# Row maxima and exponentials over two PSUM banks in one instruction

## The chip, the core and the metric

The kernel runs on one core of a Trainium2 chip. Five engines work side by side on it: TensorE (PE in the profile, with its weight loads listed as PEld), VectorE (DVE), ScalarE (ACT), GpSimd (POOL) and SyncE (SP, which here only issues transfers). They are ordered among themselves by semaphores alone. The metric is the device time of one launch in microseconds; lower is better.

## What is computed

One macaron block on x of 16 batches x 512 tokens x 256 channels. Cut to what matters:

```python
x = x + 0.5 * ffn(layernorm(x))
x = x + attn(layernorm(x))
x = x + 0.5 * ffn(layernorm(x))

def attn(x):                      # 16 heads of 16 channels
    q, k, v = rope(x @ Wq + bq), rope(x @ Wk + bk), x @ Wv + bv
    scores = einsum('bhqd,bhkd->bhqk', q, k) / 4
    return (softmax(scores) @ v) @ W0 + b0

def ffn(x):                       # x: b t d
    base = x @ W_base + b_base
    h = relu(x @ W_enc[n] + b_enc[n])            # 8 encoders
    recon = h @ W_dec[n] + b_dec[n]
    adp = connected_idx[argmin_n mean((recon - x)**2)]
    return base + relu(x @ W_down[adp] + b_down[adp]) @ W_up[adp] + b_up[adp]
```

The softmax is where this case lies. Per batch and head, the 512 x 512 scores are computed twice: once for the maximum of each row, and once, with that maximum subtracted inside the product, for the exponential.

## The kernel before

**Slots.** A batch's attention goes through 24 slots of two halves each (the function schedule, L107 to L222). Every engine walks the same list and takes the steps that are its own, so the order on each engine is written out by hand. In a half slot the attention steps come first and one or more "dense" steps behind them: pieces of the two feed-forward layers of the batches before and after, and of the projections of the next batch. The dense steps are what fills TensorE between the attention steps.

**First scores, s1** (slots 0 to 15, one head per slot). In a half slot TensorE makes two matmuls of 512 columns (L490), one into each of the two PSUM banks of bank1. VectorE takes the maximum over each bank's 512 columns (L826) into one column of mx. After four heads, L832 and L834 split the sixteen maxima into two bf16 parts, TensorE transposes them (L531), ScalarE copies them out (L733), and SyncE writes them as two more rows of the stacked queries (L465).

**Second scores, s2** (slots 5 to 20). In a half slot TensorE makes two matmuls of 512 columns (L500) into the two banks of bank2, and ScalarE takes the exponential of each bank (L718) into pr. With four heads done, **pv** (L512) multiplies the values by pr; it stands in the second half of a slot, one slot behind its s2. After every fourth pv, ScalarE copies the result out (L727).

**Signals.** Each L490 matmul raises s1_full by one and each L826 raises mx_done by one. The matmul into a bank waits for the maximum taken from that bank two matmuls ago (L489), and likewise for s2_full, ex_done and L499. TensorE waits in order: a matmul that waits holds back everything behind it on TensorE.

**Other names.** L559 are the encoder products (copied out by L772 on ScalarE), L576 and L581 the products for the reconstruction loss (reduced by L878 on VectorE), L543 transposes (copied out three times by L759 to L761 on ScalarE), L617 the base product, L633 the projections of queries and keys (L786 on ScalarE).

Of the kernel before, what the change touches and what calls it, by code (L numbers as in the profile page):

```python
# [25 lines left out]
ALU = mybir.AluOpType  # L26
# [225 lines left out]
def macaron(nc, x_in, Wq, bq, Wk, bk, Wv, bv, W0, b0, W_base, b_base, W_enc, b_enc, W_dec, b_dec, W_down, b_down,  # L252
            W_up, b_up, connected_idx, const, out):
    with ExitStack() as ctx:
# [131 lines left out]
        s1_full = sig("s1_full", H * T)  # L386
        mx_done = sig("mx_done", H * T)
# [4 lines left out]
        s2_full = sig("s2_full", H * T)  # L392
        ex_done = sig("ex_done", H * T)
# [24 lines left out]
        def _(sp):  # L418
# [49 lines left out]
            def stack_up(b, k):  # L468

                sp.wait_ge(*lo_done.at(b, k))  # L470
                sp.wait_ge(*ex_done.at(b - 2, H * T - 1))
# [10 lines left out]
        def _(pe):  # L482
            def s1(b, hd, half):

                if half == 0 and hd % 8 == 0:
                    pe.wait_ge(*stacked[2 * (hd // 8)].at(b, 0))
                    pe.wait_ge(*stacked[2 * (hd // 8) + 1].at(b, 0))
                for t in range(2 * half, 2 * half + 2):
                    pe.wait_ge(*mx_done.at(b, T * hd + t - 2))  # L489
                    pe.matmul(bank1[:, t % 2, :], stack[b.odd][0][0:KB, hd, 128 * t:128 * t + 128],  # L490
                              stack[b.odd][1][0:KB, hd, :], start=True, stop=True).then_inc(s1_full.sem, 1)

            def s2(b, n, half):

                g, t = divmod(n, T)
                if half == 0 and t == 0:
                    pe.wait_ge(*mq_done[g % 2].at(b, g // 2))
                for a in range(2 * half, 2 * half + 2):
                    pe.wait_ge(*ex_done.at(b, 4 * n + a - 2))  # L499
                    pe.matmul(bank2[:, a % 2, :], stack[b.odd][1][:, 4 * g + a, 128 * t:128 * t + 128],  # L500
                              stack[b.odd][0][:, 4 * g + a, :], start=True, stop=True).then_inc(s2_full.sem, 1)

            def pv(b, n):
# [6 lines left out]
                pe.wait_ge(*ex_done.at(b, 4 * n + 3))  # L510
# [196 lines left out]
        def _(act):  # L707
# [4 lines left out]
            def s2(b, n, half):  # L712
# [3 lines left out]
                for a in range(2 * half, 2 * half + 2):  # L716
                    act.wait_ge(*s2_full.at(b, 4 * n + a))
                    act.activation(pr[:, n % 2, a, :], bank2[:, a % 2, :], ACT.Exp, scale=SCALE).then_inc(ex_done.sem, 1)  # L718
# [92 lines left out]
        def _(dve):  # L811
# [9 lines left out]
            def s1(b, hd, half):  # L821

                for t in range(2 * half, 2 * half + 2):
                    e = T * (hd % 4) + t
                    dve.wait_ge(*s1_full.at(b, T * hd + t))
                    dve.tensor_reduce(mx[:, hd // 4 % 2, e:e + 1], bank1[:, t % 2, :], AX.X, ALU.max).then_inc(mx_done.sem, 1)  # L826
# [305 lines left out]
```

## Time and profile before

| | before |
|---|---|
| time, median of 3 runs | 2124.84 us (2119.77 to 2125.92) |
| span of the profiled execution, first to last instruction | 2119.2 us |
| TensorE busy | 1931.8 us, 91% |
| VectorE busy | 1267.6 us, 60% |
| ScalarE busy | 969.5 us, 46% |
| GpSimd busy | 516.1 us, 24% |

The profiled execution has no other time of its own on record than its span; the median of the runs is 5.6 us above it. The span holds a start of about 110 us, sixteen batches of some 120 us, and an end of about 90 us in which the last batch's second feed-forward layer runs alone. The batch that is read closely below has its s1 steps from 725.5 us and its s2 steps from 750.6 to 828 us; slot s of it is the one in which L490 works on head s. Matmuls are pipelined, so the time from one start to the next is what counts, not the length of one.

### The profile page before, as it was taken

The numbers are of one execution on the slowest core, as the hardware profiler recorded it, in microseconds if no ns is written. First come the engines' busy times: TensorE is split into PE (matmuls) and PEld (weight loads), VectorE is DVE, ScalarE is ACT, GpSimd is POOL, SyncE is SP. The second block draws the span as 40 slices with busy tenths as digits, with TensorE's granted clock in tenths as the row PEclk, the third lists the DMA queues.
The fourth block names the chain that finished last, engine by engine and source line by source line (L and its number), as shares of the span: only waits on it lengthen the run. The fifth ranks groups of instructions, "written<-read, shape, count | busy, mean of one in ns | idle before, by whom it ended". The sixth has DMA issues, their size and how long they took to land.

```text
span 2119.2 us, 34227 instructions
## 1 busy us (share of the span) xinstructions
PE 1931.8 (91%) x11304; PEld 1070.6 (51%) x11304; DVE 1267.6 (60%) x2802; ACT 969.5 (46%) x1953; POOL 516.1 (24%) x664
## 2 busy tenths in 40 slices
PE   2769899999989999999989999899999999999886
PEld 1543545555454555546455554545555464545344
DVE  6257566666656665566656666566655666665630
ACT  0125455454535455354545545354553545454431
POOL 3131313141221314122131413214141221313101
PEclk9879999999999999999999999999999999999897
DMA  3040405032040503104050321404031040504100
GB/s 101 11 90 11 90 11 100 2 65 46 24 88 11 100 12 69 33 19 93 11 101 2 71 40 28 84 11 100 12 70 32 19 93 11 100 2 85 16 11 10
DMA packets 96276, 100.03 MB, mean 47 GB/s; under 512 B 19539, under 2 KB 87764, under 8 KB 95957
## 3 DMA queue, kind: packets, MB, share of 16 engines
q1 hardware_dynamic: 95990, 97.66, 22.1%
q8 instruction: 99, 1.62, 0.3%
q14 instruction: 91, 0.75, 0.1%
q10 hardware_dynamic: 96, 0.00, 0.0%
HBM read 63.54 MB, written 33.55 MB: 46 GB/s over the span
## 4 chain that ended last, share of the span: by engine, by line
PE 76%; DVE 7%; issue 6%; ACT 4%; POOL 4%; DMA 2%; SPq 1%; POOLq 0%; ACTq 0%; DVEq 0%
PE ps L576 11%; PE ps L559 10%; PE ps L500 10%; PE ps L512 10%; PE ps L490 9%; PE ps L581 4%; PE ps L617 4%; PE ps L620 2%; PE ps L633 2%; PE ps L678 2%; PE ps L644 2%; PE ps L556 2%; PE ps L543 2%; ACT pr L718 2%; DVE xn L857 2%
## 5 line engine op out<-in xcount | busy, mean ns | idle before, releaser
L826 DVE TENSOR_REDUCE mx<-ps 128x1 f32<-128x512 f32 x1024 | 658.7, 686 | 335.4 <-PE ps L490 331.9
L718 ACT ACTIVATE pr<-ps 128x512 f32<-128x512 f32 x1024 | 556.4, 599 | 332.7 <-PE ps L500 332.6
L490 PE MATMUL ps<-stack 96*128 96x512 bf16 x1024 | 318.9, 388 | 34.9 <-issue 24.8
L500 PE MATMUL ps<-stack 98*128 98x512 bf16 x1024 | 321.3, 386 | 16.8 <-ACT pr L718 8.3
L576 PE MATMUL ps<-xn,h 128*128 128x257 f32 x1024 | 278.6, 394 | 6.7 <-ACT h L772 5.0
L512 PE MATMUL ps<-pr,va 128*32 128x512 f32 x2048 | 274.3, 608 | 4.7 <-ACT pr L718 4.7
L772 ACT ACTIVATE h<-ps 128x512 f32<-128x512 f32 x128 | 76.5, 598 | 318.7 <-PE ps L559 318.7
L576 PEld LDWEIGHTS ps<-xn,h 128*128 128x128 f32 x1024 | 182.5, 190 | 70.3 <-ACT h L772 13.2
L878 DVE CUSTOM_DVE_ANT_0 ps<-ps,gram_w 128x321 f32<-128x321 f32 x128 | 64.1, 500 | 203.0 <-PE ps L581 203.0
L500 PEld LDWEIGHTS ps<-stack 98*128 98x128 bf16 x1024 | 71.2, 100 | 214.7 <-ACT pr L718 151.4
L1023 POOL TENSOR_SCALAR rs<-mv 128x4 f32<-128x4 f32 x48 | 11.2, 234 | 684.0 <-DVE mv L846 684.0
L490 PEld LDWEIGHTS ps<-stack 96*128 96x128 bf16 x1024 | 93.3, 99 | 153.0 <-DVE mx L826 36.6
L1052 POOL TENSOR_TENSOR qb<-qb,cst 128x512 f32<-128x512 f32 x64 | 91.6, 1431 | 144.9 <-DVE qs L930 144.9
L581 PEld LDWEIGHTS ps<-h 128*64 128x64 f32 x2048 | 80.3, 136 | 85.3 <-issue 85.3
L559 PE MATMUL ps<-w_eh,xh 128*128 128x512 f32 x256 | 117.8, 460 | 0.0
L581 PE MATMUL ps<-h 128*64 128x64 f32 x2048 | 115.7, 234 | 0.0
L559 PE MATMUL ps<-w_el,xh 128*128 128x512 f32 x256 | 103.5, 404 | 0.0
L559 PE MATMUL ps<-w_eh,xl 128*128 128x512 f32 x256 | 103.4, 404 | 0.0
L936 DVE TENSOR_TENSOR parts<-qb,parts 128x512 bf16<-128x512 f32 x64 | 51.0, 797 | 82.5 <-ACT parts L796 82.4
L543 PE MATMUL ps<-cst,xn 128*128 128x128 f32 x384 | 59.5, 289 | 43.6 <-DVE xn L857 25.0
L512 PEld LDWEIGHTS ps<-pr,va 128*32 128x32 f32 x2048 | 40.5, 108 | 112.9 <-issue 89.3
L1060 POOL TENSOR_TENSOR qb<-qb,parts 128x512 f32<-128x512 f32 x64 | 74.3, 1161 | 85.4 <-ACT parts L792 85.4
(158 smaller groups left out, 2918.3 us busy)
## 6 DMA issues: line engine op xcount, KB each, us to landing
stack<-scratch SPq DMA_DIRECT2D x384, 128.0 KB, 4.1
scratch<-parts SPq DMA_DIRECT2D x64, 384.0 KB, 5.0
xin<-in_L_attn_x_dram SPq DMA_DIRECT2D x16, 512.0 KB, 3.8
out_dram<-x SPq DMA_DIRECT2D x16, 512.0 KB, 5.4
stack<-mT SPq DMA_DIRECT2D x128, 4.0 KB, 1.7
cst<-in_const_dram SPq DMA_DIRECT2D x1, 1024.0 KB
raw<-in_L_ffn_W_dec_dram SPq DMA_DIRECT2D x1, 512.0 KB
pr<-in_L_ffn_W_enc_dram SPq DMA_DIRECT2D x2, 256.0 KB
```

Of the source, the lines that this page charges most:

```text
L490: pe.matmul(bank1[:, t % 2, :], stack[b.odd][0][0:KB, hd, 128 * t:128 * t + 128], stack[b.odd][1][0:KB, hd, :], start=True, stop=True).the ...
L500: pe.matmul(bank2[:, a % 2, :], stack[b.odd][1][:, 4 * g + a, 128 * t:128 * t + 128], stack[b.odd][0][:, 4 * g + a, :], start=True, stop=T ...
L512: last = pe.matmul(bank_o[32 * a:32 * a + 32, :], va[:, t, 4 * g + a, :], pr[:, n % 2, a, :], start=(t == 0), stop=(t == T - 1))
L543: last = pe.transpose(bank[:, 128 * t:128 * t + 128], xn[s][:, t, 128 * c:128 * c + 128], ident)
L559: last = pe.matmul(bank, x[f][:, c, 128 * t:128 * t + 128], w[:, c].rearrange("p n r -> p (n r)"), start=False, stop=(c == C - 1 and x is xl))
L576: pe.matmul(bank[:, 0:D + 1], h[:, t, 128 * p:128 * p + 128], xn[f][:, t, :], start=(t == 0), stop=(t == T - 1), skip_group_check=True)
L581: last = pe.matmul(bank[R * e:R * e + R, D + 1:GT], hh, hh, start=False, stop=(t == T - 1), skip_group_check=True)
L617: pe.matmul(o, x[f][:, c, 128 * t:128 * t + 128], w[:, c, :], start=(c == 0 and n == 0), stop=False)
L718: act.activation(pr[:, n % 2, a, :], bank2[:, a % 2, :], ACT.Exp, scale=SCALE).then_inc(ex_done.sem, 1)
L772: act.activation(h[:, t, :], bank, ACT.Relu).then_inc(h_done[f].sem, 1)
L826: dve.tensor_reduce(mx[:, hd // 4 % 2, e:e + 1], bank1[:, t % 2, :], AX.X, ALU.max).then_inc(mx_done.sem, 1)
L1052: pool.tensor_tensor(q[:], q[:], v["cos"][:, S * (k // 2):S * (k // 2) + S], ALU.mult).then_inc(cos_done.sem, 1)
```

## The change

The two banks of a pair are now handled as one. TensorE waits once per pair, for the maxima (or exponentials) of the whole pair before, makes its two matmuls, and only the second raises the signal. VectorE takes two maxima with one instruction over 2 x 512 columns, ScalarE the exponentials of 1024 columns with one. The steps keep their places in the list.

```diff
-        s1_full = sig("s1_full", H * T)
-        mx_done = sig("mx_done", H * T)
+        s1_full = sig("s1_full", H * T // 2)
+        mx_done = sig("mx_done", H * T // 2)
...
-        s2_full = sig("s2_full", H * T)
-        ex_done = sig("ex_done", H * T)
+        s2_full = sig("s2_full", H * T // 2)
+        ex_done = sig("ex_done", H * T // 2)
...
             def s1(b, hd, half):
...
+                pe.wait_ge(*mx_done.at(b, 2 * hd + half - 1))
                 for t in range(2 * half, 2 * half + 2):
-                    pe.wait_ge(*mx_done.at(b, T * hd + t - 2))
-                    pe.matmul(bank1[:, t % 2, :], stack[b.odd][0][0:KB, hd, 128 * t:128 * t + 128],
-                              stack[b.odd][1][0:KB, hd, :], start=True, stop=True).then_inc(s1_full.sem, 1)
+                    last = pe.matmul(bank1[:, t % 2, :], stack[b.odd][0][0:KB, hd, 128 * t:128 * t + 128],
+                                     stack[b.odd][1][0:KB, hd, :], start=True, stop=True)
+                last.then_inc(s1_full.sem, 1)
...
             def s2(b, n, half):
...
+                pe.wait_ge(*ex_done.at(b, 2 * n + half - 1))
                 for a in range(2 * half, 2 * half + 2):
-                    pe.wait_ge(*ex_done.at(b, 4 * n + a - 2))
-                    pe.matmul(bank2[:, a % 2, :], stack[b.odd][1][:, 4 * g + a, 128 * t:128 * t + 128],
-                              stack[b.odd][0][:, 4 * g + a, :], start=True, stop=True).then_inc(s2_full.sem, 1)
+                    last = pe.matmul(bank2[:, a % 2, :], stack[b.odd][1][:, 4 * g + a, 128 * t:128 * t + 128],
+                                     stack[b.odd][0][:, 4 * g + a, :], start=True, stop=True)
+                last.then_inc(s2_full.sem, 1)
...
-                for a in range(2 * half, 2 * half + 2):
-                    act.wait_ge(*s2_full.at(b, 4 * n + a))
-                    act.activation(pr[:, n % 2, a, :], bank2[:, a % 2, :], ACT.Exp, scale=SCALE).then_inc(ex_done.sem, 1)
+                act.wait_ge(*s2_full.at(b, 2 * n + half))
+                act.activation(pr[:, n % 2, 2 * half:2 * half + 2, :], bank2, ACT.Exp, scale=SCALE).then_inc(ex_done.sem, 1)
...
-                for t in range(2 * half, 2 * half + 2):
-                    e = T * (hd % 4) + t
-                    dve.wait_ge(*s1_full.at(b, T * hd + t))
-                    dve.tensor_reduce(mx[:, hd // 4 % 2, e:e + 1], bank1[:, t % 2, :], AX.X, ALU.max).then_inc(mx_done.sem, 1)
+                e = T * (hd % 4) + 2 * half
+                dve.wait_ge(*s1_full.at(b, 2 * hd + half))
+                dve.tensor_reduce(mx[:, hd // 4 % 2, e:e + 2], bank1, AX.X, ALU.max).then_inc(mx_done.sem, 1)
```

The other lines of the diff only renumber waits on these signals to the same events.

On TensorE, at the end of slot 5 and in slot 6 of a batch in the loop, there stood before (stack and ps are the operands and banks of s1 and s2; L543 is the transpose of the second feed-forward layer's input):

```order
L500 MATMUL ps<-stack 128x512 [waits ex_done] x2
L489 REGISTER_ALU
L490 MATMUL ps<-stack 128x512 [waits mx_done]
L489 REGISTER_ALU
L490 MATMUL ps<-stack 128x512 [waits mx_done]
L543 MATMUL ps<-cst,xn 128x128 [waits xT_done1,xn_done1]
L543 MATMUL ps<-cst,xn 128x128 x3
L500 MATMUL ps<-stack 128x512 [waits ex_done] x2
```

and now:

```order
L501 MATMUL ps<-stack 128x512 [waits ex_done]
L501 MATMUL ps<-stack 128x512
L488 REGISTER_ALU
L490 MATMUL ps<-stack 128x512 [waits mx_done]
L490 MATMUL ps<-stack 128x512
L545 MATMUL ps<-cst,xn 128x128 [waits xT_done1,xn_done1]
L545 MATMUL ps<-cst,xn 128x128 x3
```

Every matmul keeps its place; the second of each pair has lost its wait (and its register step), and the first now waits for the whole pair before it.

On ScalarE, in the same stretch, before:

```order
L761 ACTIVATE qs,sxx<-ps 128x512
L717 REGISTER_ALU
L718 ACTIVATE pr<-ps 128x512 [waits s2_full]
L717 REGISTER_ALU
L718 ACTIVATE pr<-ps 128x512 [waits s2_full]
L717 REGISTER_ALU [waits pv_done]
L718 ACTIVATE pr<-ps 128x512 [waits s2_full]
L717 REGISTER_ALU
L718 ACTIVATE pr<-ps 128x512 [waits s2_full]
L759 ACTIVATE qb,sx<-ps 128x512 [waits tr_full1]
```

and now:

```order
L762 ACTIVATE qs,sxx<-ps 128x512
L718 REGISTER_ALU
L719 ACTIVATE pr<-ps 128x1024 [waits s2_full]
L718 REGISTER_ALU [waits pv_done]
L719 ACTIVATE pr<-ps 128x1024 [waits s2_full]
L760 ACTIVATE qb,sx<-ps 128x512 [waits tr_full1]
```

Two exponentials have become one of twice the width, in the same place; the copies behind it (L759, now L760) follow as before.

## Rows read from the trace of the kernel before

**Rows 1.** The profile page: TensorE's busy time, and its granted clock in 40 slices.

```profile
PE 1931.8 (91%) x11304; PEld 1070.6 (51%) x11304; DVE 1267.6 (60%) x2802; ACT 969.5 (46%) x1953; POOL 516.1 (24%) x664
...
PEclk9879999999999999999999999999999999999897
```

**Rows 2.** The page's costliest groups: busy and mean | idle before, releaser.

```profile
L826 DVE TENSOR_REDUCE mx<-ps 128x1 f32<-128x512 f32 x1024 | 658.7, 686 | 335.4 <-PE ps L490 331.9
L718 ACT ACTIVATE pr<-ps 128x512 f32<-128x512 f32 x1024 | 556.4, 599 | 332.7 <-PE ps L500 332.6
```

**Rows 3.** TensorE's waits, first batch (129 to 232 us): us in total, times, longest.

```profile
PE ps L490 <- DVE mx L826: 1.8, 6, 0.6
...
PE ps L500 <- ACT pr L718: 1.4, 4, 0.5
```

**Rows 4.** The same for the last batch (1953 to 2048 us).

```profile
PE ps L490 <- DVE mx L826: 7.9, 10, 3.3
PE ps L500 <- ACT pr L718: 2.8, 6, 0.9
```

**Rows 5.** Groups by line and shape, ScalarE and VectorE: busy us, mean ns.

```profile
L727 ACT COPY raw<-ps 128x512 f32<-128x512 f32 x64 | 37.5, 585 | 28.8 <-PE ps L512 28.8
...
L733 ACT COPY mT<-ps 32x128 bf16<-32x128 bf16 x64 | 15.8, 247 | 111.1 <-PE ps L531 111.1
...
L980 DVE TENSOR_TENSOR w_el<-pr,w_eh 128x1024 fp32r<-128x1024 f32 x1 | 1.2, 1224 | 0.0
```

**Rows 6.** Timeline of slot 6: start us, us, engine, line, count, [idle before].

```profile
755.46 0.60 PE L500 MATMUL ps<-stack 98*128 98x512 bf16 x2
...
755.88 1.09 ACT L718 ACTIVATE pr<-ps 128x512 f32<-128x512 f32 x2 [0.98 <-PE ps L500]
755.90 0.60 PE L490 MATMUL ps<-stack 96*128 96x512 bf16 x2
...
756.32 2.64 DVE L826 TENSOR_REDUCE mx<-ps 128x1 f32<-128x512 f32 x4
...
756.77 0.64 PE L500 MATMUL ps<-stack 98*128 98x512 bf16 x2
...
757.25 0.80 PE L490 MATMUL ps<-stack 96*128 96x512 bf16 x2
...
757.98 1.07 PE L512 MATMUL ps<-pr,va 128*32 128x512 f32 x8
...
759.45 0.70 PE L500 MATMUL ps<-stack 98*128 98x512 bf16 x2
```

**Rows 7.** Timeline of slot 9.

```profile
772.88 0.60 PE L490 MATMUL ps<-stack 96*128 96x512 bf16 x2
773.12 2.16 ACT L718 ACTIVATE pr<-ps 128x512 f32<-128x512 f32 x4
...
773.77 0.88 PE L500 MATMUL ps<-stack 98*128 98x512 bf16 x2 [0.30 <-ACT pr L718]
...
774.49 0.60 PE L490 MATMUL ps<-stack 96*128 96x512 bf16 x2
```

**Rows 8.** Timeline of slots 3 and 4.

```profile
743.17 0.60 PE L490 MATMUL ps<-stack 96*128 96x512 bf16 x2
...
744.96 0.60 PE L490 MATMUL ps<-stack 96*128 96x512 bf16 x2
...
745.74 0.22 PE L531 MATMUL ps<-ident_b,mx 128*32 128x128 bf16 x1 [0.17 <-DVE mx L834]
```

**Rows 9.** Timeline of slot 15.

```profile
803.37 0.60 PE L490 MATMUL ps<-stack 96*128 96x512 bf16 x2
...
805.12 0.60 PE L490 MATMUL ps<-stack 96*128 96x512 bf16 x2
```

**Rows 10.** Timeline of slots 17 and 18.

```profile
816.83 0.61 PE L500 MATMUL ps<-stack 98*128 98x512 bf16 x2
...
818.37 0.60 PE L500 MATMUL ps<-stack 98*128 98x512 bf16 x2
```

More of the change, by code:

```diff
@@ L470, in stack_up @@
                 sp.wait_ge(*lo_done.at(b, k))
-                sp.wait_ge(*ex_done.at(b - 2, H * T - 1))
+                sp.wait_ge(*ex_done.at(b - 2, H * T // 2 - 1))
                 sp.dma_start(scratch[b.odd][k].rearrange("h d a n -> (h d) a n"), parts[k % 2][:]).then_inc(put_done[k].sem, 16)
@@ L509, in pv @@
                     pe.wait_ge(*raw_done.at(b, g - 1))
-                pe.wait_ge(*ex_done.at(b, 4 * n + 3))
+                pe.wait_ge(*ex_done.at(b, 2 * n + 1))
                 for a in range(4):
@@ L821, in s1 @@
             def s1(b, hd, half):
-                for t in range(2 * half, 2 * half + 2):
-                    e = T * (hd % 4) + t
-                    dve.wait_ge(*s1_full.at(b, T * hd + t))
-                    dve.tensor_reduce(mx[:, hd // 4 % 2, e:e + 1], bank1[:, t % 2, :], AX.X, ALU.max).then_inc(mx_done.sem, 1)
+                e = T * (hd % 4) + 2 * half
+                dve.wait_ge(*s1_full.at(b, 2 * hd + half))
+                dve.tensor_reduce(mx[:, hd // 4 % 2, e:e + 2], bank1, AX.X, ALU.max).then_inc(mx_done.sem, 1)
             def split_maxima(b, g):
                 dve.wait_ge(*mT_done.at(b, g - 2))
-                dve.wait_ge(*mx_done.at(b, 4 * T * (g + 1) - 1))
+                dve.wait_ge(*mx_done.at(b, 2 * T * (g + 1) - 1))
                 dve.tensor_copy(mx2[:, g % 2, 0, :], mx[:, g % 2, :]).then_inc(mxh_done.sem, 1)
```

## The prediction, made before the changed kernel ran

> **What bounds the kernel now.** I read the page first: TensorE is busy for 1931.8 of 2119.2 us, and its clock is at the upper level in nearly every slice [rows 1]. The two groups that the change rewrites are the largest of VectorE and ScalarE, and both engines stand idle before them for over 330 us, waiting for TensorE's scores [rows 2]. So TensorE sets the pace and the other two follow. Shortening their instructions is worth nothing by itself. What counts is whether TensorE stands still, and for how long, before L490 and L500. Next the waits: in the first batch TensorE waits 6 times for a maximum and 4 times for an exponential [rows 3], in the last one 10 and 6 times [rows 4], because there are fewer dense steps between the score matmuls. Their sum is 13.9 us. In each of the 14 batches between, dense work fills the gaps and the one listed wait of this kind is the 0.30 us of slot 9 [rows 7]. That is all that faster maxima and exponentials could give back.
>
> **What the two banks do today.** While ScalarE works on one bank, TensorE may already fill the other. In slot 9 the exponentials run back to back, four in 2.16 us [rows 7]. The first starts at 773.12 and takes 0.60 [rows 2], so it ends at 773.72, and the next pair's first matmul starts at 773.77, 0.05 behind it, while the pair's second exponential still runs. After the change this matmul must wait for both.
>
> **Price of the merged instructions.** No row shows an exponential of 1024 columns. Two of 512 in a row take 1.09 us [rows 6]: that is the upper bound. The lower bound is the time of one, 0.60 [rows 2], if both banks were read at once. From the copies of 512 and 128 columns, 585 and 247 ns [rows 5], a column costs 0.88 ns, so 512 more make 0.60 + 0.45 = 1.05 us. I take that, because it is the slope of this same engine on PSUM data. The Trainium skill (ScalarE: Activation LUTs, section What ACT_TABLE_LOAD costs) states 186 ns plus 0.833 ns per column for an ACTIVATE with immediate scale and bias. By it the exponential would take 1.04 us, and the sum would come out under 1 us lower.
>
> For the maxima two in a row take about 1.3 us (four in 2.64 [rows 6]), the upper bound, and one takes 0.69 [rows 2], the lower. VectorE's operation on 1024 columns takes 1.22 [rows 5], and I take 1.22. ScalarE thus gains 0.04 us per pair and VectorE 0.1, 512 times each. All of that falls into their idle time.
>
> **Price of the later start.** An exponential starts 0.42 us behind its matmul (755.46 and 755.88) and the maximum likewise (755.90 and 756.32) [rows 6]. It now starts 0.42 behind the second one, which begins 0.22 after the first. So from the start of one pair to the earliest start of the next there are now 0.22 + 0.42 + 1.05 + 0.05 = 1.74 us for L500 and 0.22 + 0.42 + 1.22 + 0.05 = 1.91 us for L490. Before it was 0.42 + 0.60 + 0.05 = 1.07 and 0.42 + 0.69 + 0.05 = 1.16. Wherever dense work leaves less than 1.74 or 1.91, TensorE now stands still. On average a half slot lasts 120/48 = 2.5 us, so most pairs are far enough apart. The close ones are the cost.
>
> **Slot 6.** The merged exponential runs from 755.46 + 0.64 = 756.10 to 757.15, so the pair that started at 756.77 starts at 757.20, 0.43 later. L490 would follow 0.48 behind, at 757.68. The merged maxima run from 755.90 + 0.64 = 756.54 to 757.76, so L490 starts at 757.81, 0.56 later than its 757.25. Its second matmul no longer waits, which it did for 0.20 (0.80 for the two instead of 0.60), so L512 starts 0.36 late. At 759.45 the next L500 is late by those 0.36 and waits another 0.06 for an exponential that sat behind ScalarE's copies, and its second matmul saves 0.10 [all rows 6]. Left: **0.32 us**.
>
> **Slot 9.** The exponential from 773.12 now ends at 774.17 and L500 starts at 774.22, 0.45 late; its second matmul saves 0.28 (0.88 instead of 0.60). L490 would be 0.17 late, at 774.66. The merged maxima of the pair at 772.88 run from 773.52 to 774.74, so it starts at 774.79 [rows 7]. Left: **0.30 us**.
>
> **Slots 3 and 4.** L490 starts 1.79 us behind the one before, so it is 0.12 late, and its predecessor is about as close: 0.24 in all. But 0.8 us further on TensorE stands still for 0.17 before L531, for the split of the maxima [rows 8], and that split hardly moves, since the merged maxima end at 743.17 + 0.12 + 0.64 + 1.22 = 745.15, about where the two ended. That idle time swallows the delay. Left: **0.07 us**.
>
> **Slots 15, 18 and 20.** Two L490 pairs are 1.75 apart instead of 1.91 [rows 9]: **0.16**. Two L500 pairs are 1.54 apart instead of 1.74 [rows 10]: **0.20**. One more pair of L500 in slot 20 is of the same kind and I take the same **0.20**. No wait of TensorE behind them would swallow these.
>
> **Sum.** 0.32 + 0.30 + 0.07 + 0.16 + 0.20 + 0.20 = 1.25 us per batch, 14 batches: 17.5. The first and last batch have these too (2.5), and beside the one of slot 9 they have 9 and 15 more waits on a bank [rows 3, 4]; each turns from a short wait on one bank into a long one on two, at the 0.30 of slot 9: 24 x 0.30 = 7.2. Together **+27.2 us** on the span of 2119.2. The fewer waits, signals and register steps I cost at nothing: two L500 matmuls with a signal each already follow each other at 0.22 us, where 512 columns at 2.4 GHz need 0.213, so at most 0.007 x 1024 = 7 us could be there. The median stands 5.6 us above the profiled span, and I add to the median: 2124.8 + 27.2 = **2152.0 us**.
>
> **Rivals.**
>
> The clock. After the change TensorE stands still for longer at a stretch in the first and last batch, where the rows already have slices with digits 7 and 8 [rows 1]. If the lower level of 1.2 GHz holds there for 10 to 20 us more, those run at half speed and cost 5 to 10 more, and any such stretch in the middle adds to it: about 2163 to 2180. Against it: the new pauses are 0.2 to 0.45 us each, and the slices of the middle all show 9.
>
> The cushion (no measurable difference). Every delay could be swallowed as in slots 3 and 4, by waits that do not move. Then 2125 to 2131 results. Against it: in slots 6, 9, 15 and 18 the rows show no idle time on TensorE close behind. It decides if the waits on L531, on transfers and on copies behind a close pair exceed 0.2 us.
>
> The signals (also no difference, from the other side). The Trainium skill (TensorE: Matmul & The Clock Gate, section The cost: per-tile semaphore tail) counts 26.3 ns for each increment that matmuls raise. By it the 1024 dropped ones would give back 27 us. The mechanism here would be a gap behind each signalling matmul; the rows bound it at 7 us in all, which gives 2145, and a full return gives 2125.
>
> The faster instruction (faster than before). If one instruction over two banks takes no longer than 0.62 us, that is ends by 756.72, the pair at 756.77 is not held up, nor are the others, and the waits that exist go: 13.9 us in the end batches and 14 x 0.30 = 4.2 between, so 2124.8 - 18.1 = 2106.7. The place is slot 6 and the point 0.62 us. For it: nothing but the bound. Against it: 1024 columns take 1.22 us on VectorE, and ScalarE's copies grow by 0.88 ns per column [rows 5].
>
> **How the numbers follow.** Forecast (2134 to 2163): 0.75. Clock: 0.10. Cushion or signals: 0.11, of which some still ends over 2131. Faster instruction: 0.04. The upper prices (1.09 and 1.3) would add 0.04 to 0.08 at each of 6 places in 16 batches, about 6 us; no cushion in slots 3 and 4 adds 0.17 x 16 = 2.7; the lower end has smaller waits in the first and last batch and a cushion at two more places, 0.4 x 14 = 5.6, and the 7 us of the signals. With the 3 us by which single runs differ, and part of the clock's case, the range is 2135 to 2171. A difference under 0.3%, some 6 us, can't be told from none here: faster 0.04, same 0.11, slower 0.85.
>
> **What would show it.** The exponential should read near 1.05 us and the maxima near 1.22, each starting about 0.64 behind its pair's first matmul. TensorE's waits before L500 and L490 should appear in the middle batches at slots 6 and 9, with 0.2 to 0.45 us each, and none on the pair's second matmul. ScalarE's busy time should fall by some 20 us and VectorE's by some 50 (512 x 0.04 and 0.1) while the span grows. The prediction is wrong if slot 6 grows by less than 0.1 us, if the merged instructions take less than 0.9 us, or if the span grows mainly in stretches at the lower clock.

## The result, and the profile after

| | before | after |
|---|---|---|
| time, median (range) | 2123.78 us (2119.77 to 2125.92) | 2145.56 us (2142.59 to 2146.55) |
| ratio of the times | | 1.0102, 95% interval 1.0086 to 1.0118 |
| span of the profiled execution | 2119.2 us | 2144.5 us |
| mean granted clock over the span | 0.967 | 0.967 |

The change costs 1%: 21.8 us between the medians, 25.3 us between the profiled spans. The forecast was 27.2 on the span and 2152.0 for the median. Measured once more beside another kernel (e12 below), the changed kernel stood at 1.0134 (1.0114 to 1.0154). So the cost is known as 1.0 to 1.3%, and ratios of different groups of runs are compared here only to about 0.3%.

The page of the changed kernel: busy time of each engine, TensorE's granted clock in 40 slices, and the costliest groups (busy us, mean ns | idle before, what ended most of it). They answer to [rows 1, 2].

```profile
PE 1932.7 (90%) x11304; PEld 1057.7 (49%) x11304; DVE 1238.4 (58%) x2290; ACT 939.0 (44%) x1441; POOL 514.6 (24%) x664
...
PEclk9879999999999999999999999999999999999897
...
L826 DVE TENSOR_REDUCE mx<-ps 128x2 f32<-128x1024 f32 x512 | 626.5, 1224 | 408.6 <-PE ps L490 406.3
L719 ACT ACTIVATE pr<-ps 128x1024 f32<-128x1024 f32 x512 | 524.2, 1024 | 395.0 <-PE ps L501 393.7
```

Both groups got cheaper, 658.7 to 626.5 us and 556.4 to 524.2, and both engines are busy for some 30 us less. That time went into their idle time, which grew by 60 to 75 us before these same lines. TensorE's busy time and clock did not change, so the 25 us are time in which TensorE stood still. A learner who read only the busy shares would have called this change a gain.

TensorE's waits, by line and by what it waited for (us in total, times, longest), whole run:

```profile
PE ps L501 <- ACT pr L719: 32.2, 60, 1.6
PE ps L490 <- issue: 26.7, 5, 5.8
PE ps L490 <- DVE mx L826: 13.9, 11, 2.7
...
PE ps L501 <- DMA stack<-mT: 2.7, 4, 1.5
```

The wait for an exponential was 8.3 us in 24 places in the kernel before and is now 32.2 in 60. The wait for a maximum went from 9.7 in 16 to 13.9 in 11. Of these lines the first batch (129 to 233 us) holds

```profile
PE ps L501 <- ACT pr L719: 7.1, 9, 1.2
PE ps L490 <- DVE mx L826: 3.5, 4, 1.3
```

where [rows 3] had 1.4 and 1.8, and the last batch (1969 to 2073 us) holds

```profile
PE ps L490 <- DVE mx L826: 10.4, 7, 2.7
PE ps L501 <- ACT pr L719: 8.0, 9, 1.6
```

where [rows 4] had 7.9 and 2.8. These lists leave out a wait that is shorter than 0.15 us, so the places are better read from the timeline. Here is the batch of [rows 6 to 10] again: start us, us, engine, line, [idle before]. First slots 3 and 4, then slots 6 and 9.

```profile
750.41 0.60 PE L490 MATMUL ps<-stack 96*128 96x512 bf16 x2
...
752.34 0.60 PE L490 MATMUL ps<-stack 96*128 96x512 bf16 x2
...
754.26 0.61 PE L490 MATMUL ps<-stack 96*128 96x512 bf16 x2
...
754.84 0.22 PE L533 MATMUL ps<-ident_b,mx 128*32 128x128 bf16 x1
...
764.56 0.60 PE L501 MATMUL ps<-stack 98*128 98x512 bf16 x2
765.00 0.60 PE L490 MATMUL ps<-stack 96*128 96x512 bf16 x2
765.20 1.03 ACT L719 ACTIVATE pr<-ps 128x1024 f32<-128x1024 f32 x1 [1.20 <-PE ps L501]
765.64 1.22 DVE L826 TENSOR_REDUCE mx<-ps 128x2 f32<-128x1024 f32 x1 [0.20 <-PE ps L490]
766.28 0.61 PE L501 MATMUL ps<-stack 98*128 98x512 bf16 x2 [0.24 <-ACT pr L719]
766.92 0.60 PE L490 MATMUL ps<-stack 96*128 96x512 bf16 x2
767.45 1.07 PE L514 MATMUL ps<-pr,va 128*32 128x512 f32 x8
...
768.92 0.59 PE L501 MATMUL ps<-stack 98*128 98x512 bf16 x2
...
782.30 0.60 PE L490 MATMUL ps<-stack 96*128 96x512 bf16 x2
782.55 1.02 ACT L719 ACTIVATE pr<-ps 128x1024 f32<-128x1024 f32 x1
...
783.62 0.60 PE L501 MATMUL ps<-stack 98*128 98x512 bf16 x2 [0.72 <-ACT pr L719]
784.22 0.61 PE L490 MATMUL ps<-stack 96*128 96x512 bf16 x2
```

What to see: subtract the start of the same matmul in [rows 6] and watch the difference grow. It is 9.10 as slot 6 begins (755.46 and 764.56), 9.51 at the next L501 (756.77 and 766.28), 9.67 at the L490 behind it, and 9.47 at L514, because the pair's second matmul waits no longer. In slots 3 and 4 the L490 pairs stand 1.93 and 1.92 apart, the full hold that was forecast as 1.91, and L533 has no idle time before it where [rows 8] had 0.17: the delay ate it. The two close pairs of slot 15 and those of slot 18 read

```profile
812.86 0.60 PE L490 MATMUL ps<-stack 96*128 96x512 bf16 x2
814.78 0.60 PE L490 MATMUL ps<-stack 96*128 96x512 bf16 x2
...
826.52 0.60 PE L501 MATMUL ps<-stack 98*128 98x512 bf16 x2
828.24 0.61 PE L501 MATMUL ps<-stack 98*128 98x512 bf16 x2
```

1.92 apart where they were 1.75, and 1.72 where they were 1.54 [rows 9, 10]. These two distances are the whole mechanism in two numbers.

### The profile page after: what moved, and what is told of

Same layout as the page of the kernel before. It is cut to its first block, busy times and chain, and to the rows that moved or that the text cites. A ratio compares the mean times of both kernels' runs of the same rounds, so it can differ in the third digit from the quotient of the medians.

```text
span 2144.5 us, 32063 instructions
## 1 busy us (share of the span) xinstructions
PE 1932.7 (90%) x11304; PEld 1057.7 (49%) x11304; DVE 1238.4 (58%) x2290; ACT 939.0 (44%) x1441; POOL 514.6 (24%) x664
## 4 chain that ended last, share of the span: by engine, by line
PE 76%; DVE 7%; issue 6%; ACT 5%; POOL 4%; DMA 1%; POOLq 0%; SPq 0%; ACTq 0%; DVEq 0%
PE ps L578 11%; PE ps L501 10%; PE ps L490 10%; PE ps L561 10%; PE ps L514 9%; PE ps L619 5%; PE ps L583 4%; ACT pr L719 3%; PE ps L622 3%; PE ps L635 2%; PE ps L680 2%; PE ps L646 2%; DVE mx L826 2%; PE ps L558 2%; DVE xn L857 2%
## 5 line engine op out<-in xcount | busy, mean ns | idle before, releaser
L826 DVE TENSOR_REDUCE mx<-ps 128x2 f32<-128x1024 f32 x512 | 626.5, 1224 | 408.6 <-PE ps L490 406.3
L719 ACT ACTIVATE pr<-ps 128x1024 f32<-128x1024 f32 x512 | 524.2, 1024 | 395.0 <-PE ps L501 393.7
L490 PE MATMUL ps<-stack 96*128 96x512 bf16 x1024 | 315.3, 390 | 43.2 <-issue 26.7
L501 PE MATMUL ps<-stack 98*128 98x512 bf16 x1024 | 311.3, 386 | 37.1 <-ACT pr L719 32.2
L514 PE MATMUL ps<-pr,va 128*32 128x512 f32 x2048 | 274.7, 609 | 3.7 <-ACT pr L719 3.7
L501 PEld LDWEIGHTS ps<-stack 98*128 98x128 bf16 x1024 | 63.6, 100 | 220.1 <-ACT pr L719 160.4
L490 PEld LDWEIGHTS ps<-stack 96*128 96x128 bf16 x1024 | 83.2, 99 | 176.8 <-DVE mx L826 85.2
L514 PEld LDWEIGHTS ps<-pr,va 128*32 128x32 f32 x2048 | 40.5, 108 | 121.4 <-issue 103.0
```

The costliest lines, as they stand in the source:

```text
L490: last = pe.matmul(bank1[:, t % 2, :], stack[b.odd][0][0:KB, hd, 128 * t:128 * t + 128], stack[b.odd][1][0:KB, hd, :], start=True, stop=True)
L501: last = pe.matmul(bank2[:, a % 2, :], stack[b.odd][1][:, 4 * g + a, 128 * t:128 * t + 128], stack[b.odd][0][:, 4 * g + a, :], start=True, ...
L514: last = pe.matmul(bank_o[32 * a:32 * a + 32, :], va[:, t, 4 * g + a, :], pr[:, n % 2, a, :], start=(t == 0), stop=(t == T - 1))
L719: act.activation(pr[:, n % 2, 2 * half:2 * half + 2, :], bank2, ACT.Exp, scale=SCALE).then_inc(ex_done.sem, 1)
L826: dve.tensor_reduce(mx[:, hd // 4 % 2, e:e + 2], bank1, AX.X, ALU.max).then_inc(mx_done.sem, 1)
```

## The experiments

The theory: what costs is the hold, the time from one pair's first matmul to the earliest start of the next pair. Its terms are the start of the second matmul behind the first, the lag of the consumer behind that second matmul, the instruction, and the release, from the instruction's end to the next pair's start. It is now 0.22 + 0.416 + 1.024 + 0.054 = 1.72 us for L501 and 0.22 + 0.416 + 1.225 + 0.056 = 1.92 us for L490 (medians over all 512 pairs, and for the release the smallest value). The closest pairs in the trace stand 1.720 and 1.915 apart. TensorE pays where pairs are closer than that. For each kernel below the delay added at each place, in us per batch, is the growth of the difference in start times against the kernel before, as read above, averaged over the 14 middle batches:

| place | forecast | after | e1 exponentials only | e2 maxima only | e3 pair signals, narrow instructions | e4 own start, common release |
|---|---|---|---|---|---|---|
| slots 3 and 4 | 0.07 | 0.13 | 0 | 0.14 | 0.27 | 0.01 |
| slot 6 | 0.32 | 0.26 | 0.20 | 0.25 | 0.33 | 0.21 |
| slot 9 | 0.30 | 0.31 | 0.15 | 0.31 | 0.37 | 0.22 |
| slot 15 | 0.16 | 0.17 | 0 | 0.17 | 0.22 | 0 |
| slot 18 | 0.20 | 0.19 | 0.19 | 0 | 0.25 | 0.03 |
| slot 20 | 0.20 | 0.16 | 0.16 | 0 | 0.22 | 0.22 |
| sum | 1.25 | 1.22 | 0.70 | 0.87 | 1.66 | 0.69 |
| time against before | 1.0128 | 1.0102 | 1.0067 | 1.0089 | 1.0198 | 1.0091 |

**e1, the exponentials alone.** Bank2 is handled by pairs as in the change, bank1 as before.

```diff
+                pe.wait_ge(*ex_done.at(b, 2 * n + half - 1))
...
+                act.activation(pr[:, n % 2, 2 * half:2 * half + 2, :], bank2, ACT.Exp, scale=SCALE).then_inc(ex_done.sem, 1)
```

> Only the second scores are changed: one exponential over both banks and one signal per pair each way; the maxima stay two instructions with their own signals. Theory (a pair can no longer be filled while the pair before is being read, so TensorE stands still where two pairs are closer than about 1.7 us): per batch L501 is held up 0.42 in slot 6, 0.43 in slot 9, 0.19 in slot 18, 0.32 in slot 20, and gets back 0.20 to 0.30, 0.28 and 0.15 where the second matmul of the pair waited before: about 0.7 per batch, 11 in all, and 2 more in the first and last batch: before + 13, about 2137. Rival (the loss is the wide instruction or its signal as such, the same for each of the 512): half of the 22 us of the full change, about 2135, but spread over all 32 pairs of a batch at 0.02 each and not at four places. Rival (the loss comes from the maxima alone): about 2124.

Measured: 1.0067 (1.0052 to 1.0082), 2135.68 us. Only places with close L500 pairs are late. Slot 9 of this kernel:

```profile
779.15 0.61 PE L500 MATMUL ps<-stack 98*128 98x512 bf16 x2
...
779.84 1.02 ACT L718 ACTIVATE pr<-ps 128x1024 f32<-128x1024 f32 x1
...
780.92 0.60 PE L500 MATMUL ps<-stack 98*128 98x512 bf16 x2 [0.72 <-ACT pr L718]
```

**e2, the maxima alone.** The reverse.

```diff
+                pe.wait_ge(*mx_done.at(b, 2 * hd + half - 1))
...
+                dve.tensor_reduce(mx[:, hd // 4 % 2, e:e + 2], bank1, AX.X, ALU.max).then_inc(mx_done.sem, 1)
```

> Only the first scores are changed: one maximum over both banks and one signal per pair each way; the exponentials stay as before. Theory: L490 is held up about 0.13 twice in slots 3 and 4 (partly swallowed before the transpose of the maxima), 0.36 net in slot 6, 0.30 in slot 9, 0.17 in slot 15: about 0.85 per batch, 14 in all, and 4 more in the first and last batch: before + 18, about 2141. Since the exponential and the maximum hold up TensorE at the same places (slots 6 and 9), the two halves of the change must add up to more than the whole: 13 + 18 = 31 against 22. Rival (a cost per instruction): the halves add up to the whole, 22, and this one gives about 2135.

Measured: 1.0089 (1.0073 to 1.0105), 2142.06 us. Its slot 6:

```profile
765.24 1.23 DVE L826 TENSOR_REDUCE mx<-ps 128x2 f32<-128x1024 f32 x1 [0.20 <-PE ps L490]
...
766.52 0.61 PE L490 MATMUL ps<-stack 96*128 96x512 bf16 x2 [0.40 <-DVE mx L826]
```

The reduction ends at 766.47 and the matmul that it holds starts 0.05 later. The two halves add to 1.56%, the whole costs 1.02 to 1.34%. With the intervals of these ratios, and 0.3% between groups of runs, the totals alone decide little; the places do. The table shows it: in slots 6 and 9 a close L500 pair and a close L490 pair are interleaved, so one delay covers the other (0.20 + 0.25 against 0.26, and 0.15 + 0.31 against 0.31), while slots 3, 4, 15, 18 and 20, where one kind stands alone, add up within 0.01. A price per wide instruction could not do that.

**e3, the waits and signals of pairs, but two narrow instructions each.**

```diff
+                act.activation(pr[:, n % 2, 2 * half, :], bank2[:, 0, :], ACT.Exp, scale=SCALE)
+                act.activation(pr[:, n % 2, 2 * half + 1, :], bank2[:, 1, :], ACT.Exp, scale=SCALE).then_inc(ex_done.sem, 1)
```

and the same for the two maxima.

> The changed kernel with its waits and one signal per pair, but with two instructions of 512 columns behind each other for each exponential pair and each maximum pair, as before the change. Theory: the pair is held as before the change plus the later start, and each hold is longer than in the changed kernel by 1.09 - 1.02 = 0.07 and 1.29 - 1.22 = 0.07 us. At some six places per batch that adds 0.3 to 0.4, so the changed kernel + 6, about 2151. Rival (the wide instruction itself is the cost, not the waits): back to about 2124. Rival (only the number of instructions on ScalarE and VectorE matters): a loss of tens of us more.

Measured: 1.0198 (1.0179 to 1.0217), 2161.65 us, one and a half times to twice the cost of the change. Slot 9:

```profile
788.62 0.59 ACT L719 ACTIVATE pr<-ps 128x512 f32<-128x512 f32 x1
789.10 0.60 ACT L720 ACTIVATE pr<-ps 128x512 f32<-128x512 f32 x1
...
789.75 0.61 PE L501 MATMUL ps<-stack 98*128 98x512 bf16 x2 [0.79 <-ACT pr L720]
```

The two narrow exponentials take 1.08 us from 788.62 to 789.70, the wide one 1.02. That is the gain that the wide instruction brings, and it shows as 0.05 to 0.07 for each held pair of the table (slots 3 and 4 have two). So given common waits and signals, one wide instruction is better than two narrow ones. What costs is the common wait. The direction was expected, the size was not: about 42 us instead of 28. The places explain 1.66 - 1.22 = 0.44 us per batch more than the change, some 7 us over 16 batches. Between the two profiled spans lie 15.3 us: 10.9 in the 14 middle batches (these places and the turns from one batch to the next), 2.0 in the first batch, 2.0 in the last, and the rest in the start and the end. The granted clock was a little lower as well: 0.964 of 2159.8 us instead of 0.967 of 2144.5. At the lower of two levels, 1.2 instead of 2.4 GHz, the mean falls by half the share, so this is about 155 us at the lower level instead of 142. Whether that cost anything is not shown. e11 and e12 below differ by about as much (0.969 and 0.967, that is 133 and 142 us) and take the same time.

**e4, each bank's instruction starts on its own matmul, only the release is common.**

```diff
+                for a in range(2 * half, 2 * half + 2):
+                    act.wait_ge(*s2_full.at(b, 4 * n + a))
+                    last = act.activation(pr[:, n % 2, a, :], bank2[:, a % 2, :], ACT.Exp, scale=SCALE)
+                last.then_inc(ex_done.sem, 1)
```

> Separates the two parts of the hold. As the changed kernel, TensorE waits once per pair for the whole pair before, but each matmul raises its own signal and each bank has its own exponential and maximum of 512 columns, which start behind their own matmul as before the change; only the second of them raises the signal back. Theory: the later start (0.22 us) is gone, the common release stays. Hold per pair is 0.42 + 1.09 + 0.05 = 1.56 instead of 0.64 + 1.02 + 0.05 = 1.71, and 1.76 instead of 1.91. Slots 3, 4, 15 and 18 are then far enough apart (1.79, 1.75 and 1.54 us) and cost nothing; slots 6, 9 and 20, where ScalarE's other work sets the start, keep 0.1, 0.2 and 0.2. About 0.6 per batch and 4 in the end batches: before + 13, about 2137. If the common release alone made the loss it would stay near 2146, if the late start alone, near 2124.

Measured: 1.0091 (1.0074 to 1.0107), 2140.64 us. The late start of 0.22 us matters where the pair stands alone: slots 3, 4, 15 and 18 are free again. By the totals alone (1.0091 against 1.0102) the two kernels can't be told apart; the places do it. The late start does not matter in slot 9:

```profile
782.85 0.61 PE L500 MATMUL ps<-stack 98*128 98x512 bf16 x2
...
783.54 1.08 ACT L718 ACTIVATE pr<-ps 128x512 f32<-128x512 f32 x2
...
784.67 0.61 PE L500 MATMUL ps<-stack 98*128 98x512 bf16 x2 [0.78 <-ACT pr L718]
```

The exponentials start 0.69 behind the first matmul, as in the changed kernel (781.86 and 782.55) and in e1 (779.15 and 779.84), because a copy of ScalarE is in front of them. There the common release alone starts the pair 0.49 late, where the changed kernel starts it 0.43 late. Both parts of the change therefore cost. The places give 0.69 x 16 = 11 us and 19 were measured. The other 8 lie outside them, in the end batches and at the turn from one batch to the next.

**e5, half the width.** From the second batch on the wide instructions take 256 columns per bank, with the waits and signals of the change. The kernel leaves out the exponentials of the other columns and half of each maximum; TensorE does all its work.

```diff
+                c = S if initial(b) else S // 2
+                act.activation(pr[:, n % 2, 2 * half:2 * half + 2, 0:c], bank2[:, :, 0:c], ACT.Exp, scale=SCALE).then_inc(ex_done.sem, 1)
```

> The changed kernel with its waits and signals as they are, but from the second batch on the exponential and the maximum of a pair each cover only the first 256 columns of either bank, so they take as long as one of 512 did; the exponentials of the other columns are left as they were and the maxima miss half the columns. TensorE does all its work. Theory (the length of the hold decides): a pair is held 0.64 + 0.60 + 0.05 = 1.29 us for L501 and 0.64 + 0.69 + 0.05 = 1.38 for L490, shorter than the closest distances of 1.31 and 1.41 in slot 6. All standing still at the close places is gone, that of the kernel before too (0.58 in slot 9, 0.3 in slot 6 per batch): before - 12, about 2110, with the first batch still as in the changed kernel. Rival (one wait for the whole pair costs by itself): stays near 2145. Rival (signals and wide instructions cost per instruction): 2135 to 2145.

Measured: 0.9933 (0.9918 to 0.9949), 2107.49 us. Slots 6 and 9:

```profile
757.21 0.60 PE L501 MATMUL ps<-stack 98*128 98x512 bf16 x2
757.85 0.60 ACT L720 ACTIVATE pr<-ps 128x512 f32<-128x512 f32 x1 [1.63 <-PE ps L501]
...
758.52 0.60 PE L501 MATMUL ps<-stack 98*128 98x512 bf16 x2
...
774.60 0.59 ACT L720 ACTIVATE pr<-ps 128x512 f32<-128x512 f32 x1
...
775.25 0.60 PE L501 MATMUL ps<-stack 98*128 98x512 bf16 x2 [0.29 <-ACT pr L720]
```

In slot 6 the pairs stand 1.31 apart, as they did at 755.46 and 756.77 [rows 6], with no wait. In slot 9 the wait is 0.29, that of [rows 7], though the expectation had it gone; the waits of a pair's second matmul are gone instead. With the same common wait and the same fewer signals, half the length takes the whole cost away and more. So neither the single wait nor the single signal costs anything like the 22 us by itself. One rival is left by this run alone: it also takes a fifth of the work off VectorE and ScalarE (977.7 and 739.6 us busy instead of 1238.4 and 939.0). e6 and e7 answer it, as they leave that work nearly as it was.

**e6, single instructions at the close places.** In the first and last batch, and at ten of the 64 pairs of each of the 14 batches between, the two banks stay apart; the other 54 pairs are wide.

```diff
+CLOSE1 = (6, 7, 12, 18, 30)
+CLOSE2 = (2, 3, 8, 25, 29)
...
+                if split2(b, 2 * n + half):
...
+                    act.wait_ge(*s2_full.at(b, 4 * n + 2 * half + 1))
+                    act.activation(pr[:, n % 2, 2 * half:2 * half + 2, :], bank2, ACT.Exp, scale=SCALE).then_inc(ex_done.sem, 2)
```

> The changed kernel's wide instructions everywhere except for the pairs whose successor stands close behind them: L490 pairs 6, 7, 12, 18 and 30, and L500 pairs 2, 3, 8, 25 and 29 of the 32 of a batch, and all pairs of the first and last batch. These keep two instructions of 512 columns, each bank with its own signal and its own release. 54 of 64 pairs in the 14 middle batches stay merged. Theory (only the close places cost): back to the time before, 2121 to 2124, although most pairs are merged. Rival (a cost per merged pair or per wide instruction): 54/64 of 14/16 of the 22 us stay, about 2139.

Measured: 1.0025 (1.0012 to 1.0038), 2128.7 us. Three quarters of the cost are back. Every place of the table is at zero: slot 6 again has its L490 pairs 1.35 apart, with the 0.80 of [rows 6] (L490 is L506 here):

```profile
756.73 0.60 PE L506 MATMUL ps<-stack 96*128 96x512 bf16 x2
...
758.08 0.80 PE L506 MATMUL ps<-stack 96*128 96x512 bf16 x2
```

The 5 us that stay are not at any place of the attention. In the starts they appear as some 0.4 us per batch between the last s2 of one batch and the first s1 of the next; their cause stays open.

**e7 and e8, the order.** If closeness is what costs, moving dense work between close pairs must pay, before and after. One encoder product of the second layer goes from slot 8, second half, to slot 9, first half, in e7 in the kernel before, in e8 in the changed one.

```diff
-            if at == (8, 1): step("en", p, 1, 2)
+            if at == (9, 0): step("en", p, 1, 2)
```

> The kernel before with one dense step moved: the third encoder product of the second feed-forward layer goes from the second half of slot 8, where TensorE also has a pv, to the empty first half of slot 9, on TensorE and ScalarE alike. Theory: in slot 9 two L500 pairs stand 1.34 us apart because that half holds no dense step; with 1.7 us of encoder matmuls between them the 0.30 and 0.28 us for which TensorE stands still there are gone: 0.58 in each of 16 batches, 9 us: about 2113. Rival (TensorE then waits elsewhere instead, for the encoder's copies by ScalarE, or slot 8 becomes close): 2121 as before.

> The changed kernel with the same dense step moved from slot 8 to slot 9. Theory: the changed kernel's standing still in slot 9, 0.73 for L501 and 0.12 for L490 beside it, about 0.88 us per batch in all, goes: changed kernel - 13, about 2132, and it stays behind the kernel before with the same move by the cost of slots 3, 4, 6, 15, 18 and 20, some 0.9 per batch, and the end batches, about 18 us. Rival (the loss is in every pair, not in places): the move gives both kernels the same 9 us.

Measured: e7 0.9967 (0.9953 to 0.9982), 2116.68 us; e8 1.0049 (1.0032 to 1.0065), 2134.16 us. Slots 8 and 9 of e7:

```profile
767.60 0.61 PE L500 MATMUL ps<-stack 98*128 98x512 bf16 x2
...
769.57 0.61 PE L500 MATMUL ps<-stack 98*128 98x512 bf16 x2
...
770.00 1.09 ACT L718 ACTIVATE pr<-ps 128x512 f32<-128x512 f32 x2 [0.55 <-PE ps L500]
```

The next pair follows at 772.34, so all are at least 1.97 apart, beyond the hold of 1.72 that a wide instruction would make, and the four exponentials that ran back to back [rows 7] are two and two. One moved step takes the 0.30 us wait of slot 9 out of each batch. **e7 is faster than both kernels.** The change put onto it still costs 17.5 us. In a new order the merged instructions are no better, only less harmful.

**e9, banks apart in the first and last batch only.** As e6, with no close places named.

> The changed kernel in the 14 middle batches; in the first and the last batch each bank has its own instruction, signal and release, as before the change. It weighs the part of the end batches. Theory as in the prediction: the first and last batch hold 2.5 + 7.2 = 9.7 of the 27, and the places of the middle batches, at the 1.2 us per batch that the changed kernel's trace shows, 17. By it this comes out at the changed kernel - 8 to 9, about 2137. Rival (TensorE in the end batches has idle time enough to swallow the longer holds): 2145.

Measured: 1.0101 (1.0077 to 1.0124), 2142.95 us, where 2137 was expected. The end batches did come back: the first now adds -2.8 us instead of +2.8, the last -2.0 instead of +6.7. But the middle batches lost it again: each grows by 2.3 us against the kernel before, where those of the changed kernel grow by 1.0. Of these 1.3 us, 0.4 lie at the six places and 0.65 before the score matmuls of slot 1. At that second point single batches jump by some 2 us in these traces, and e12, with the code of the changed kernel, stands 0.3 per batch from it there; so this part says little of the edit. The 0.4 was a surprise. Slot 9 of e9, and the maxima of the same pair in the changed kernel:

```profile
783.72 0.60 PE L506 MATMUL ps<-stack 96*128 96x512 bf16 x2
...
784.43 1.22 DVE L853 TENSOR_REDUCE mx<-ps 128x2 f32<-128x1024 f32 x1 [2.54 <-PE ps L506]
```

```profile
782.93 1.23 DVE L826 TENSOR_REDUCE mx<-ps 128x2 f32<-128x1024 f32 x1 [2.56 <-PE ps L490]
```

784.43 is 0.71 behind its pair's first matmul, 782.93 only 0.63 behind 782.30. Over all wide instructions the median lag behind the second matmul is 0.476 us for the exponentials and 0.485 for the maxima in e9 (and in e6 and e10), against 0.416 for both in the changed kernel. The 0.06 and 0.07 at each held pair make the 0.4.

**e10, the split of e6 in the order of e7.**

> The kernel with wide instructions except at the close places and in the end batches, and the encoder product moved from slot 8 to slot 9. Theory: merged pairs are worth nothing where TensorE does not wait, so it lies with the kernel before with the same move, 2113 to 2120, and no lower. Rival (the 0.07 us that ScalarE and VectorE each save per merged pair is worth something once the close places are open): 2105 to 2110.

Measured: 0.9994 (0.9980 to 1.0007), 2120.29 us: as fast as the kernel before, and no faster than e7 (two groups of runs; whether it is slower is not shown). Fewer and wider instructions on two engines with idle time bring nothing even where they hold nobody up.

**e11 and e12, the later start by itself.** In e9 both matmuls of a pair raise the signal, in the changed kernel only the second. Was that what delayed the start? e11 is the changed kernel with both signals and nothing else; e12 is the changed kernel as it is, beside it.

```diff
-                    last = pe.matmul(bank1[:, t % 2, :], stack[b.odd][0][0:KB, hd, 128 * t:128 * t + 128],
-                                     stack[b.odd][1][0:KB, hd, :], start=True, stop=True)
-                last.then_inc(s1_full.sem, 1)
+                    pe.matmul(bank1[:, t % 2, :], stack[b.odd][0][0:KB, hd, 128 * t:128 * t + 128],
+                              stack[b.odd][1][0:KB, hd, :], start=True, stop=True).then_inc(s1_full.sem, 1)
```

> The changed kernel, but both matmuls of a pair raise the signal, and the wide instruction waits for the second value. One term alone is put back: 1024 increments by TensorE. Theory: an increment costs the matmuls nothing (two starts of a pair stay 0.22 us apart), but the consumer starts later, 0.48 behind the second matmul's start instead of 0.416, as in the kernels with split pairs. That is 0.06 to 0.07 more at each of the six places (slots 3/4 to 20), about 0.4 us per batch, 6 to 8 us with the end batches: 2151 to 2154, ratio to the kernel before 1.013 to 1.014. Rival 1, the late start came from the split pairs or their other waits: then the wide instruction starts at 0.416 and the time is that of the changed kernel, 2145.6. Rival 2, each increment costs the matmul 26 ns: then the two starts of a pair are 0.24 to 0.25 apart and the time is 27 us more, 2172.

> The changed kernel once more, on the same chip as the one in which both matmuls signal, so that the two can be compared without the difference between chips. Expected: ratio 1.010 to the kernel before, wide instructions 0.416 us behind the second matmul, and 6 to 8 us less than the kernel in which both matmuls signal. If the two have the same time, the later start is hidden and the middle places are not what sets the pace.

Measured: e11 1.0121 (1.0105 to 1.0137), e12 1.0134 (1.0114 to 1.0154): the same time. Slot 6 of e11:

```profile
765.03 0.60 PE L500 MATMUL ps<-stack 98*128 98x512 bf16 x2
...
765.68 1.02 ACT L717 ACTIVATE pr<-ps 128x1024 f32<-128x1024 f32 x1 [1.20 <-PE ps L500]
```

The wide exponential starts 0.65 behind the pair's first matmul, and the median lag behind the second is 0.416 in e11 too. My theory of the late start falls: the matmuls' signals are not its cause. What is left apart between e9 and e11 is that in e9 each wide instruction raises its own signal by two instead of one, and that the program has a second form of the step for its end batches. The traces show more. The matmul's signal comes 0.39 us behind the second matmul's start in both kernels. The maximum of e11 starts 0.024 behind that signal, the wide one of e9 0.092. In e9 a wait instruction of its own stands before each of the 448 wide maxima (count, duration in ns, first and last start, from the list of their lines):

```profile
L852 DVEq EVENT_SEMAPHORE  x448: 21/21/21, 239.3 to 1945.7; - x150
```

The same holds for the 448 wide exponentials, and for all wide ones of e6 and e10. Every maximum that raises its signal by one, wide or narrow, carries the wait itself, and those of e9's end batches start 0.023 behind the signal in the same program. So the later start goes with the signal raised by two and the wait set apart before it, and not with the second form. (ScalarE's exponentials show the same 0.023 and 0.083 in batches 3 to 14, but the changed kernel has 0.083 for many in its first two and last two batches too; why is open.)

The pair's two starts stay 0.227 us apart for L501 and 0.229 for L490 (means over all pairs), with one signal and with two, so the 1024 dropped increments cost nothing that shows.

## Why the prediction was right or wrong

**Sign, mechanism and place: right.** TensorE paces the kernel, the two instructions were hidden, and the common wait lengthens the hold. e5 shows it from one side (hold shortened, cost gone), e6 from another (holds broken up at ten pairs, most of the cost gone), e7 from a third (pairs moved apart in the kernel before, time gained).

**The prices.** The exponential was taken as 1.05 us from the slope of ScalarE's copies and measured 1.024. The Trainium skill's formula (ScalarE: Activation LUTs, section What ACT_TABLE_LOAD costs) had given 1.04, so the measured value lies a little below both. The maxima were taken as 1.22 and measured 1.224, the start lag 0.42 against 0.416, the release 0.05 against 0.054 and 0.056.

**Place by place.** The sum of the six places was 1.25 and is 1.22, but two terms were mis-sized and cancel. Slot 6 was 0.32 and is 0.26: the forecast had a further wait of 0.06 at its last L500, and the row at 768.92 shows none. Slots 3 and 4 were 0.07 and are 0.13: the forecast let the idle time before L533 swallow all but 0.07 of 0.24, but in the mean over the batches it gives back 0.13 of 0.26 only. I had read one batch of fourteen, and the idle time before L531 changes from batch to batch: 0.17 in eight of them, none in the other six. Slot 20, priced by likeness to slot 18 without its own rows, was 0.20 and is 0.16.

**What the sum lacked.** A term below zero: in slot 13 the matmuls come 0.12 us per batch nearer. Before, TensorE waited there in some batches for the transfer of the maxima, as here two batches before the one read above:

```profile
546.05 0.60 PE L500 MATMUL ps<-stack 98*128 98x512 bf16 x2 [0.52 <-DMA stack<-mT]
```

In all, L500 waited 4.4 us for it, 1.2 of them in the middle batches; now it is 2.7, with none in the middle. This looks like the "cushion" rival at one more place, but it is not one that swallows the new delays. In six of the 14 middle batches the transfer took 3.3 to 3.8 us from issue to landing before, and 1.74 in the others; now it takes 1.73 to 1.95 in all. And e6 and e7, which add no delay at the places ahead of it, come 0.12 and 0.09 nearer there too. Why the transfer lands sooner is open. It is worth 1.7 us over the middle batches.

**The end batches.** The 24 waits at 0.30 and the two sets of places made 9.7 us: 3.95 for the first, 5.75 for the last. They measured 2.8 and 6.7, 9.5 together. The split between them is off, so that the sum fits is partly luck. Over the last batch the granted clock was 0.86 (1969 to 2073 us) against 0.93 before (1953 to 2048). By half the share that is 29 us at the lower level instead of 13. How much of the 6.7 us this cost is not shown, but it can't be most: e7's last batch had 0.86 too (1943 to 2038 us) and grew by 1.7 us only.

**The sum and the rest.** 14 x 1.22 = 17.1 at the places and 9.5 in the end batches make 26.6, and slot 13 takes 1.7 off. The start before the first score matmul is 1.0 later, and the end some 1.3. That makes 27.2, and 25.3 were measured. The 1.9 in between lie at the turns of the batches, where TensorE waits up to 5.8 us with nothing in the profile to release it (L490, issue), and before slot 1. e12 shows how far these go with the code unchanged: its last s2 is 29.0 us behind that of the kernel before, that of the first profile 24.0, with 1.22 us per batch at the places in both. So differences of 4 us between two profiles say nothing here unless they show at a place.

**Median and span.** I added the cost to the median, 5.6 us above the span of before. After, median and span are only 1.1 us apart. That is 4.5 of the 6.4 us by which the forecast was above the measured median.

**The engines' busy time: a miss of size.** ScalarE was to fall by 20 and VectorE by 50 us. Both fell by 30 (30.5 and 29.2). Before, 556.4 / 512 = 1.087 us of busy time went to two exponentials and 658.7 / 512 = 1.287 to two maxima, so a pair saves 1.087 - 1.024 = 0.06 us on either engine, 32 us in all. For ScalarE the wide price was 0.03 too high, and for VectorE I had saved 0.10 from the 2.64 us of four maxima in a row in one spot [rows 6], where the division that the page's group allows gives 0.06.

**The rivals.** The clock: falls for the change, whose mean is 0.967 as before; it moved into the last batch and out of others. The cushion: true at slots 3 and 4, as forecast, and worth half of their delay instead of all; slot 13 is no case of it. The signals: fall. The Trainium skill (TensorE: Matmul & The Clock Gate, section The cost: per-tile semaphore tail) counts 26.3 ns for each increment in the tail behind tiles packed side by side in the array. Carried over to these matmuls, which are not packed, that would be an estimate of 27 us for the 1024 put back in e11. But e11 and e12 take the same time within 0.3%, and the mean distance of a pair's two matmuls changes by less than a nanosecond, so in this kernel an increment costs nothing that shows. The faster instruction: falls at 1.024 us against its limit of 0.62.

The Trainium skill (Perfetto Trace Analysis, section Optimizing Scalar/DVE Operations) says: "If Scalar/Vector aren't saturated, but are causing bubbles on other engines, breaking up instructions may allow work to be completed sooner." This case is the reverse edit and agrees: engines busy for 46 and 60% of the span, instructions joined, 21.8 us lost.

## What to carry to other kernels

Two banks handled one by one are a double buffer; handled by one instruction they are a single one of twice the size. Before joining instructions, compute the new hold (second matmul's start, start lag, instruction, release; here 1.72 and 1.92 us instead of 1.07 and 1.16) and look in the timeline for pairs of the pacing engine's matmuls that are closer than that, in several batches and not in one. The same list of close pairs shows what to do instead: moving one dense step between them gained 0.3%, more than any join did.

## What was not expected of the hardware

A wide instruction that raises its signal by two started 0.476 (ScalarE) and 0.485 us (VectorE) behind the second matmul, against 0.416 for both engines in five other kernels (medians). It was seen in all of e6, e9 and e10. The matmuls' signals are not the reason, as e11 shows; the traces have a separate wait instruction in front of each such wide instruction, and none in front of those that raise by one. The wide instructions also saved the same 0.06 us per pair on both engines, though the two differ by 0.2 us in their length.
